# Gathers of expert rows two at a time, twenty ahead of the scatters

## What was changed

Only two gathers may be in flight: each waits for the landing of the last but one (before: of the eighth before it). Twenty gathers are issued ahead of the scatters in place of 32. The other 28 follow behind three of every four scatters; before, the other 16 followed behind every second one.

```diff
         NX = 32
-        ROWS_SEM = 8
+        AHEAD = 20
+        IN_FLIGHT = 2
...
-        xr_in = [sem(f"xr_in{i}") for i in range(ROWS_SEM)]
+        xr_in = [sem(f"xr_in{i}") for i in range(IN_FLIGHT)]
...
                 def rows(s):
-                    if s >= ROWS_SEM:
-                        pool.wait_ge(xr_in[s % ROWS_SEM], 16 * (s // ROWS_SEM))
+                    if s >= IN_FLIGHT:
+                        pool.wait_ge(xr_in[s % IN_FLIGHT], 16 * (s // IN_FLIGHT))
                     if s >= NX:
                         pool.wait_ge(xT_full, s - NX + 1)
                     pool.indirect_dma_start(xr[:, s % NX, :], None, tokens_of,
-                                            bass.IndirectOffsetOnAxis(token[:, s:s + 1], 0)).then_inc(xr_in[s % ROWS_SEM], 16)
-
-                for s in range(NX):
+                                            bass.IndirectOffsetOnAxis(token[:, s:s + 1], 0)).then_inc(xr_in[s % IN_FLIGHT], 16)
+
+                for s in range(AHEAD):
                     rows(s)
+                gathered = AHEAD
                 pool.wait_ge(rows_out, 16 * B)
                 for s in range(TILES):
...
-                    if s % 2 == 0 and NX + s // 2 < TILES:
-                        rows(NX + s // 2)
+                    if s % 4 < 3 and gathered < TILES:
+                        rows(gathered)
+                        gathered += 1
...
                 def turn_rows(s):
-                    pe.wait_ge(xr_in[s % ROWS_SEM], 16 * (s // ROWS_SEM + 1))
+                    pe.wait_ge(xr_in[s % IN_FLIGHT], 16 * (s // IN_FLIGHT + 1))
```

## What the kernel has to compute

```python
B, S, D = 4, 512, 256
def _L1_ffn_ref(x, router_w, gate_up_w, down_w, shared_gate_w, shared_up_w, shared_down_w):
    logits = einsum('btc,ec->bte', x, router_w)            # 16 experts
    top_vals, top_idx = top_k(logits, 2)
    gates = sigmoid(top_vals)
    ...
    gu = einsum('nc,ech->neh', xf, gate_up_w)              # 256 -> 512
    gate, up = split(gu, 2, axis=-1)
    out_all = einsum('neh,ehc->nec', silu(gate) * up, down_w)
    moe = einsum('ne,nec->nc', w_full, out_all)            # w_full: the gates of the chosen two
    ...
    shared = einsum('bts,cs->btc', silu(sg) * su, shared_down_w)
    return moe + shared
```

## Baseline

| what | value |
|---|---|
| median of 3 runs | 1428.7 us (1428.03 to 1435.34) |
| the profiled execution: time, span | 1433.7 us, 1431.9 us |
| granted TensorE clock, mean | 0.96 of full speed |
| TensorE busy over the span | 89% |
| issues of gathers: the first, and the 32nd | at 1207.70 us and 1246.48 us, one per 1.25 us |
| TensorE busy, 1225 to 1230 / 1230 to 1235 / 1235 to 1250 | 5.00 us / 0.16 us / 0.00 us |
| DMA moved, 1205 to 1225 / 1235 to 1250 | 365 to 380 GB/s / 80 to 105 GB/s |

### One profiled run, no edit

How to read it: one execution, slowest core, us unless ns; L and a number is a source line. 1 busy time by engine, 2 the same in 40 slices (tenths; PEclk the granted TensorE clock), 3 DMA queues, 4 the chain that set the end, 5 groups by cost and what they waited for, 6 DMA issues and landing times. The chain is left out here.

```text
span 1431.9 us, 18238 instructions
## 1 busy us (share of the span) xinstructions
PE 1274.6 (89%) x5674; PEld 569.5 (40%) x5674; DVE 893.4 (62%) x2046; ACT 662.7 (46%) x1245; POOL 526.9 (37%) x735
## 2 busy tenths in 40 slices
PE   5899989989998999999999999988988889399996
PEld 2232423323343333543543534542423245255653
DVE  4889779788887885476486485587675132033332
ACT  2345455566545655455465465466655421012222
POOL 4534150173222312243253262245130214616655
PEclk9799999999999999999999999999999799799999
DMA  8472413315412232232232321326330019514330
GB/s 257 122 254 61 155 46 96 119 45 177 148 33 57 88 96 69 67 78 63 71 79 60 89 76 44 104 82 127 89 82 2 16 33 320 172 31 61 54 45 9
DMA packets 113200, 131.66 MB, mean 92 GB/s; under 512 B 16966, under 2 KB 93254, under 8 KB 112851
## 3 DMA queue, kind: packets, MB, share of 16 engines
q1 hardware_dynamic: 102835, 119.91, 28.9%
q0 software_dynamic: 10272, 10.58, 4.4%
HBM read 83.38 MB, written 48.53 MB: 92 GB/s over the span
## 5 line engine op out<-in xcount | busy, mean ns | idle before, releaser
L1265 DVE TENSOR_REDUCE Mx<-bank 128x1 f32<-128x512 f32 x512 | 339.9, 686 | 221.0 <-PE bank L1007 217.1
L891 ACT ACTIVATE prob<-bank 128x512 f32<-128x512 f32 x576 | 332.8, 594 | 264.6 <-PE bank L1033 259.6
L1033 PE MATMUL bank<-QS,KS 99*128 99x512 bf16 x768 | 300.4, 393 | 45.9 <-ACT prob L891 27.2
L1007 PE MATMUL bank<-KS,QS 96*128 96x512 bf16 x768 | 299.8, 392 | 12.0 <-DVE Mx L1262 6.7
L1046 PE MATMUL bank<-prob,V 128*17 128x512 f32 x1536 | 211.8, 625 | 0.7 <-ACT prob L891 0.7
L891 ACT ACTIVATE prob<-prob 128x512 f32<-128x512 f32 x192 | 120.9, 630 | 158.9 <-DVE prob L1276 158.0
L1033 PEld LDWEIGHTS bank<-QS,KS 99*128 99x128 bf16 x768 | 75.0, 98 | 248.6 <-ACT prob L891 130.6
L1007 PEld LDWEIGHTS bank<-KS,QS 96*128 96x128 bf16 x768 | 76.2, 100 | 121.6 <-issue 50.4
L1560 POOL DMA_INDIRECT out<-yt,home x48 | 75.1, 1566 | 82.1 <-ACT yt L1584 40.5
L1262 DVE CUSTOM_DVE_ANT_0 bank<-bank,ff_h 128x512 f32<-128x512 f32 x128 | 87.9, 696 | 22.3 <-PE bank L1007 21.8
L728 POOL TENSOR_SCALAR parts<-rest 128x512 bf16<-128x512 f32 x48 | 29.7, 618 | 185.4 <-DVE rest L1231 184.8
(11 more groups left out here) (176 smaller groups left out, 1844.9 us busy)
## 6 DMA issues: line engine op xcount, KB each, us to landing
stack_scr<-parts SPq DMA_DIRECT2D x48, 384.0 KB, 2.6
QS<-stack_scr SPq DMA_DIRECT2D x48, 384.0 KB, 4.5
KS<-stack_scr SPq DMA_DIRECT2D x48, 384.0 KB, 5.2
stack_scr<-parts SPq DMA_DIRECT2D x48, 256.0 KB, 2.9
w_gu<-in_gate_up SPq DMA_DIRECT2D x16, 512.0 KB
stack_scr<-parts SPq DMA_DIRECT2D x48, 128.0 KB, 2.8
cT<-in_ctxT SPq DMA_DIRECT2D x8, 512.0 KB
w_dn<-in_down SPq DMA_DIRECT2D x16, 256.0 KB
```

Source lines behind the costliest of these rows:

```text
L891: act.activation(prob[:, u % NP_, j, :], src, ACT.Exp, scale=CAST).then_inc(exp_done, 1)
L1007: pe.matmul(m, QS[0:STACK, h, qt * P:(qt + 1) * P], KS[0:STACK, h, :], start=True, stop=True).then_inc(s_full, 1)
L1033: pe.matmul(bankT[e % NT][:, :], KS[0:ROWS, h, kt * P:(kt + 1) * P], QS[0:ROWS, h, :], start=not on_pe, stop=True).then_inc(t_full, 1)
L1265: dve.tensor_reduce(dst, b, AX.X, ALU.max).then_inc(s_read, 1)
```

## Timing with the edit

Change in run time: -1.2%.

| | median | runs | ratio to before |
|---|---|---|---|
| before | 1433.39 us (1428.03 to 1440.32) | 10 | |
| after | 1416.78 us (1411.33 to 1420.95) | 10 | 0.9877, 95% interval 0.985 to 0.9903 |

The profiled execution of the changed kernel took 1418.83 us, its span is 1417.1 us (before 1431.9). Its granted clock is 0.968. TensorE's busy time is the same (1273.1 against 1274.6 us): work was not saved, a standstill was.

The account below looks back on a forecast made before the run. The prediction took the expert stage to be held by ScalarE's unexplained 36.18 us wait, then by GpSimd's gathers. Minus 20 ahead plus 6 in the loop took 1428.7 to about 1414.7 us; predicted 1415, range 1400 to 1434.

Parts of the forecast that it names:

- Loop start about 24 us earlier: Expert loop on TensorE, 1268.61 us before, would start near 1244 because TensorE, idle from about 1230 to 1254, goes on at once.
- Instruction fetches held up behind a backlog of gather descriptors: Expert stage: taken as the reason for ScalarE's unexplained wait of 36.18 us, from 1216.45 to 1252.65 us.
- backlog: Gather descriptors queued during the burst of 32 gathers, said to hold up instruction fetches; with two in flight it is gone.
- Gathers: five or six until the weights are in, then one per 1.9 us: GpSimd ahead of the scatters: weights in about 1228, 20 gathers done near 1256, first scatter near 1257 instead of 1277.17 us.
- Minus 20 us: Gain ahead of the scatter loop: first scatter near 1257 us instead of 1277.17.
- The loop gives back 6 us: Scatter loop: 12 more gathers on GpSimd at 1.31 us, up to 16 us, partly falling into waits for landings; plus 6.
- The strongest other side: Fetches starve while any gather is outstanding, until about 1254: nothing gained, loop loses 6 to 10 us, 1436 us; slower 0.17.

## Afterwards

### Why the prediction was right, and where its reason was not

**The outcome.** Forecast 1415 us, measured 1416.78 us (before 1433.39). The main cause: before, GpSimd issued the gathers ahead of the scatters back to back, one per 1.25 us, and while that burst ran, TensorE's signals to VectorE and ScalarE took effect ever later, up to 27 us. TensorE stood idle from about 1230 to 1254 us for it (4.16 us busy of 24 between 1226 and 1250 us; after the change 23.02). With each gather waiting for the landing of the last but one, the gathers come at 1.57 us on average and no signal is late. With that cap put in alone the idle time was gone, but the kernel took 1421.45 us against 1429.78. With the pace slowed to 1.44 us by idle work on GpSimd and nothing else changed, it took 1411.69 against 1433.7 us, with signals 2 to 3 us late near the end of the burst.

**Loop start about 24 us earlier, near 1244 us.** Right in size: 1244.77 against 1268.61 us. The reason given for it was not; it follows.

**"Instruction fetches held up behind a backlog of gather descriptors", as what the engines waited for.** Not borne out, in both halves. The DMA table of the kernel before from 1226 to 1256 us, in which VectorE was released twice and ScalarE once, lists its queues whole:

```profile
q0 software_dynamic: 920, 2.49, 29.9%
q1 hardware_dynamic: 558, 0.55, 5.4%
```

No packet of an instruction queue is among them; the nearest moved at 1218 to 1220 us, at the start of the wait, and at 1278 to 1280 us, long after it. An engine that had waited for instructions should show one just ahead of its release. The Trainium skill, "Runtime: NRT & Kernel Launch", section "Instruction fetch mechanics", says that instructions come in blocks of 16 KiB over a DMA queue of the engine's own. The 49 packets of one instruction queue in this profile, 0.80 MB, agree with that size; a second instruction queue moved 44 packets of about 8 KB (0.36 MB), which does not. Besides, adjacent adds on VectorE were each late on their own, and with the burst held until the weights had landed three of them were freed together with ScalarE within 0.24 us. What is held up looks like signals, and not code.

The "backlog" was wrong too, in the sense of gathers outstanding. With at most four in flight and 32 ahead, waiting for a landing never once delayed the last 24 gathers, and ScalarE still stood 21.0 us. What the runs show in its place: at 1.25 us a gather, signals were late from the 10th gather on beside the weights' traffic and by the 13th without it; at 1.44 us from about the 24th, and then by only 2 to 3 us. That fits something which such a burst fills faster than it drains, but this is an inference. The change was effective because a cap of two also sets the pace. What exactly piles up no run settled, nor whether TensorE sends its signals late, they arrive late, or the results themselves are late (the profile models the ends of matmuls).

**Gathers: five or six until the weights are in, then one per 1.9 us, the 20 done near 1256, first scatter near 1257 us.** The count was about right (six by 1224.72 us, eight by 1228.41). The pace was mis-sized by taking a scatter's landing for a gather's: from 1227.16 to 1247.61 us 13 gaps took 1.57 us each on average, in place of 1.9. So the last gather ahead was issued at 1247.61 us, and the first scatter at 1253.33 us waited for its data from ScalarE instead. Minus 20 us forecast, minus 23.8 measured (26.4 counted from the first gather).

**The loop gives back 6 us.** It gave back 9.5 us. Twelve more gathers beside the scatters cost GpSimd 12 x 1.31 = 15.7 us, and only about 6 us of these fell into waits it had anyway, not 10. Over all nine kernels the loop took 155.5 to 156.9 us with 28 gathers beside the scatters and 147.0 to 148.3 us with 16, whatever else was changed.

**The strongest other side: the standstill lasts as long as any gather is outstanding, 1436 us.** It did not come. With two in flight there is nearly always one outstanding, and no signal was late.

**The sum.** Minus 20 plus 6 was forecast, minus 23.8 plus 9.5 measured: two errors of 3.8 and 3.5 us of opposite sign, and a later start of the stage by 2.6 us in the profiled execution that is in the first of them. From the medians the gain is 16.6 us (1433.39 to 1416.78), from the two profiled executions 14.8; the forecast counted 14 us down from a first median of 1428.7. That the total came within 2 us is therefore partly luck: the two errors of size cancelled, and the cap that was meant to empty a backlog worked by slowing the pace.

### What to carry to other kernels

When engines wait on "another core or an unknown queue" in a kernel of one core, look at what GpSimd issues meanwhile: a long run of indirect DMAs back to back may be holding up the other engines' signals, and here spacing them by 0.19 us more was nearly the whole cure. A cap on the number in flight does it only where it also slows the pace or breaks up the run. Each indirect DMA moved from ahead of a loop into it costs its issue time there if the issuing engine paces the loop (here 9.5 of 15.7 us), so first try to slow a burst a little before shortening it: 32 gathers at 1.44 us ahead and 16 beside gave 0.9836 (0.9807 to 0.9865), the cap of two with 20 ahead 0.9877 (0.985 to 0.9903). The two intervals just overlap; from the first gather to the last scatter the first is 3 us shorter.

### What the runs showed of the hardware

- During a burst of indirect gathers of 128 rows of 1 KB at one per 1.25 us, ScalarE and VectorE went on up to 27 us after TensorE's matmuls for them were over by the profile; read here as delayed semaphore signals. The DMA engines were far from full meanwhile: 0.38 busy, 105 GB/s between 1226 and 1250 us.
- GpSimd saw the landings of its own gathers in time: with four in flight it never waited in unbroken runs of 20 and 24 gathers at 1.25 us.
- The delay grows through the burst (adds 5.7, 8.4 and 18.2 us apart before the change) and ends 4 to 6 us after the last gather is issued: the last engine went on 6.2 us after it before the change, 4.5 with twenty ahead alone, 4.5 and 4.9 with the burst held for the weights (eight and four in flight), and 5.3 with a cap of four and 32 ahead. At 1.44 us a gather it was 2 to 3 us and hardly grew.
- TensorE's own issue slowed in it as well (gaps up to 2.21 us with a cap of four and 32 ahead). Before the change, TensorE stood idle from 1230.16 to 1254.02 us, and its granted clock was at the lower level, 1.2 GHz (half of full speed), between 1235 and 1255 us; the next 8 matmuls took 6.0 us in place of 3.4.
